# A Mamba and gated-layer kernel on eight cores: first norms in one root, a warmed TensorE, the maximum of dt on VectorE, new places for small operations

## The diff under test

The input of the first half is loaded in two parts with a semaphore for each. The first root mean square is no longer taken of the normalised rows: from the variance v, VectorE makes v * (1 + EPS) + EPS * EPS, GpSimd takes its inverse root, and VectorE makes the rows of the first norm from the input in one operation. TensorE does 24 products of the identity ahead of its first transposes. From stage 1 on VectorE makes max(x, 0) of dt. Dozens of places in the tables change, most of them by a quarter or a half of a step; of the tables the diff below shows TensorE's for the state-only stage and a part of VectorE's (`behind` is the reversed sum of dt that only the state-only stage needs).

```diff
-    "states": {"norm": 3.25, "x0": 3.75, "x1": 4, "x2": 5.25, "x3": 5.75, "conv0a": 7.25, "conv0b": 7.25,
-             "conv1a": 7.5, "conv1b": 7.5, "xdba": 8.5, "xdbb": 8.5, "dt0": 9, "dt1": 9, "dt2": 9, "dt3": 9,
-             "dtT0": 11.25, "dtT1": 12.75, "dtT2": 22.25, "dtT3": 26.5},
+    "states": {"norm": 3.25, "x0": 3.75, "x1": 4, "x2": 5.0, "x3": 5.75, "conv0a": 7.25, "conv0b": 7.25,
+             "conv1a": 7.0, "conv1b": 7.5, "xdba": 8.5, "xdbb": 8.5, "dt0": 9, "dt1": 9, "dt2": 9, "dt3": 9,
+             "dtT0": 14.25, "dtT1": 14.25, "dtT2": 22.25, "dtT3": 25.5},
...
-    "full": {"convolve": 7.25, "rest0": 10.25, "rest1": 10.25, "sum0": 12, "sum1": 12.5, "dtu0": 12.5, "dtu1": 12.5,
-             "dtu2": 12.5, "dtu3": 12.5},
-    "states": {"convolve": 7.25, "rest0": 11.25, "rest1": 11.25, "sum0": 12.5, "sum1": 12.5, "dtu0": 12.5,
-             "dtu1": 12.5, "dtu2": 12.5, "dtu3": 12.5, "behind0": 12.5, "behind1": 12.5, "behind2": 12.5,
-             "behind3": 12.5},
-    "last": {"low0": 2, "low1": 3.5, "low2": 5.5, "low3": 7.75, "low4": 8.5, "low5": 10.5, "convolve": 9.75,
-             "rest0": 12.5, "sum0": 12.75, "rest1": 13.5, "sum1": 13.5, "dtu0": 13.5, "dtu1": 14, "exact": 15.25,
-             "dtu2": 15.75, "dtu3": 15.75},
-    "first": {"diagonals0": 1, "diagonals1": 1.75, "rest1": 17.25, "sum1": 17.5, "dtu1": 17.5, "dtu2": 17.75,
-             "dtu3": 18.5},
-    "output": {"gate0": 10.75, "gate1": 12.25, "gate2": 15.5, "gate3": 17, "residual0": 19, "residual1": 19},
-    "output_last": {"gate0": 9.25, "gate1": 9.25, "gate2": 15.0},
+    "full": {"convolve": 7.25, "relu0": 9.75, "relu1": 9.75, "relu2": 9.75, "relu3": 9.75, "rest0": 10.25,
+             "rest1": 10.25, "sum0": 12, "sum1": 12.5, "dtu0": 12.5, "dtu1": 12.5, "dtu2": 12.5, "dtu3": 12.5},
+    "states": {"convolve": 7.25, "relu0": 9.75, "relu1": 9.75, "relu2": 9.75, "relu3": 11.25, "rest0": 11.25,
+             "rest1": 11.25, "sum0": 12.5, "sum1": 12.5, "dtu0": 12.5, "dtu1": 12.5, "dtu2": 12.5, "dtu3": 12.5,
+             "behind0": 15.5, "behind1": 16.5, "behind2": 19.5, "behind3": 22.5},
+    "last": {"low0": 2, "low1": 3.5, "low2": 4.5, "low3": 7.75, "low4": 8.75, "low5": 10.5, "convolve": 9.75,
+             "relu0": 12.25, "relu1": 12.25, "relu2": 12.25, "relu3": 12.25, "rest0": 12.5, "sum0": 12.75,
+             "rest1": 13.5, "sum1": 13.5, "dtu0": 13.75, "dtu1": 14, "exact": 15.5, "dtu2": 14.5, "dtu3": 16.0},
+    "first": {"diagonals0": 1, "diagonals1": 2.25, "rest1": 17.25, "sum1": 17.5, "dtu1": 17.5, "dtu2": 17.75,
+             "dtu3": 19.5},
...
@@ -131,6 +131,7 @@
 
 
 WARM_END = 100
+WARM_HEAD = 24
 
 
 def pe_conv(v):
@@ -340,7 +341,7 @@
             raw = [late.sb(f"raw{i}", [P, TOK]) for i in range(4)]
 
         consts_made = sem("consts_made")
-        x_loaded = [sem(f"x_loaded{h}") for h in range(HALVES)]
+        x_begun, x_loaded = sem("x_begun"), [sem(f"x_loaded{h}") for h in range(HALVES)]
         stats_made, mom_made, var_made, rstd_made, y_made = (
             sem(n) for n in ("stats_made", "mom_made", "var_made", "rstd_made", "y_made"))
         carry_loaded, small_loaded = sem("carry_loaded"), sem("small_loaded")
@@ -371,14 +372,14 @@
 
         ln_one_made, aneg_made, sq_made, hn_made, hnT_made, xi_made = (
             sem(f"{n}_made") for n in ("ln_one", "aneg", "sq", "hn", "hnT", "xi"))
-        conv_taken, dt_taken = sem("conv_taken"), sem("dt_taken")
+        conv_taken, abs_made, relu_made = sem("conv_taken"), sem("abs_made"), sem("relu_made")
         u_made, z_made, gate_made, xdb_made = (sem(f"{n}_made") for n in ("u", "z", "gate", "xdb"))
         e_made, one_e_made, ln_made, skip_made, decay_made, yg_made = (
             sem(f"{n}_made") for n in ("e", "one_e", "ln", "skip", "decay", "yg"))
         lost_made = sem("lost_made")
         lead_made, tail_saved, diag_made = sem("lead_made"), sem("tail_saved"), sem("diag_made")
 
-        first_rows_full, inverse_made = sem("first_rows_full"), sem("inverse_made")
+        first_rows_full = sem("first_rows_full")
         conv_done, skip_summed = sem("conv_done"), sem("skip_summed")
         rest_made, dt_made, dtu_made = sem("rest_made"), sem("dt_made"), sem("dtu_made")
         scan_done, suffix_made = sem("scan_done"), sem("suffix_made")
@@ -489,7 +490,8 @@
             elif what == "xdb":
                 engine.wait_ge(xdb_made, v + 1)
             elif what == "dt":
-                engine.wait_ge(dt_taken, 2 * (EC * v + i + 1))
+                engine.wait_ge(abs_made, EC * v + i + 1)
+                engine.wait_ge(relu_made, EC * v + i + 1)
             elif what == "dtT":
                 engine.wait_ge(dtuT_made, EC * v + i + 1)
             elif what == "z":
@@ -613,7 +615,8 @@
                 row = STATES + g * GROUP
                 sp.dma_start(*spread(c_all[g], bc_rows[v % 2][row:row + GROUP, :])).then_inc(c_loaded[g], 16)
 
-            sp.dma_start(r[0][:], tokens_view(xs(0))).then_inc(x_loaded[0], 16)
+            sp.dma_start(r[0][:, 0:NT // 2, :], tokens_view(xs(0))[:, 0:NT // 2, :]).then_inc(x_begun, 16)
+            sp.dma_start(r[0][:, NT // 2:NT, :], tokens_view(xs(0))[:, NT // 2:NT, :]).then_inc(x_loaded[0], 16)
             load_vec(0)
             load_win(0)
             sp.dma_start(carry_sb[:], carry).then_inc(carry_loaded, 16)
@@ -915,6 +918,8 @@
                             inject(u, k + 1, [n for n in range(GROUP) if INJECT_AT[n] == at])
 
             pe.wait_ge(consts_made, 2)
+            for _ in range(WARM_HEAD):
+                pe.matmul(slot[0][:, 0:P], ident[:], ident[:], start=True, stop=True)
             norm_transposes(0)
             in_projection_x(0, range(EC))
             for n in range(len(PE_CONV_FIRST)):
@@ -1059,8 +1064,9 @@
                 for c in chunks:
                     act.wait_ge(dt_full, EC * v + c + 1)
                     bias, from_dt = vec[:, V_DTBIAS + c:V_DTBIAS + c + 1], work_bank("dt", v, c)
-                    act.activation(dt[h][:, c, :], from_dt[:], ACT.Relu, bias=bias).then_inc(dt_taken, 1)
-                    act.activation(dtu[h][:, c, :], from_dt[:], ACT.Abs, bias=bias).then_inc(dt_taken, 1)
+                    if v == 0:
+                        act.activation(dt[h][:, c, :], from_dt[:], ACT.Relu, bias=bias).then_inc(relu_made, 1)
+                    act.activation(dtu[h][:, c, :], from_dt[:], ACT.Abs, bias=bias).then_inc(abs_made, 1)
 
             def take_dtT(v, c):
                 if v > 0:
@@ -1087,7 +1093,7 @@
 
             def softplus_exp(v, cs=slice(0, EC)):
                 h, n = v % 2, cs.stop - cs.start
-                act.wait_ge(dt_taken, 2 * (EC * v + cs.stop))
+                act.wait_ge(abs_made, EC * v + cs.stop)
                 act.activation(dtu[h][:, cs, :], dtu[h][:, cs, :], ACT.Exp, scale=-1.0).then_inc(e_made, n)
                 act.wait_ge(e_made, EC * v + cs.stop)
                 act.wait_ge(tail_saved, v // HALVES + 1)
@@ -1220,7 +1226,6 @@
             act.activation(ln_one[:], zeros[:, 0, 0:1], ACT.Ln, bias=1.0).then_inc(ln_one_made, 1)
             make_diag(0)
             act.preload_act_table_set("silu_and_others")
-            normalise(0)
             take_hnT(0)
             act.wait_ge(carry_loaded, 16)
             lead(0)
@@ -1253,20 +1258,26 @@
         @block.vector
         def _(dve):
             def normalise_input(h):
-                dve.wait_ge(x_loaded[h], 16)
                 for t in range(NT):
+                    if h == 0 and t == 0:
+                        dve.wait_ge(x_begun, 16)
+                    elif t == 0 or (h == 0 and t == NT // 2):
+                        dve.wait_ge(x_loaded[h], 16)
                     dve.bn_stats(stats[:, t, :], r[h][:, t, :]).then_inc(stats_made, 1)
                 for t in range(NT):
                     dve.wait_ge(stats_made, NT * h + t + 1)
                     dve.bn_aggr(mom[:, t, :], stats[:, t, :]).then_inc(mom_made, 1)
                 dve.wait_ge(mom_made, NT * (h + 1))
+                if h == 0:
+
+                    dve.tensor_scalar(msq[:], mom[:, :, 1], 1.0 + EPS, EPS * EPS, ALU.mult, ALU.add).then_inc(sq_made, NT)
                 dve.tensor_scalar(var[:], mom[:, :, 1], EPS, None, ALU.add).then_inc(var_made, 1)
+                if h == 0:
+                    dve.wait_ge(rs_made, 2)
+                    for t in range(NT):
+                        dve.tensor_scalar(hn(t), r[h][:, t, :], mom[:, t, 0:1], rs[:, t:t + 1],
+                                          ALU.subtract, ALU.mult).then_inc(hn_made, 1)
                 dve.wait_ge(rstd_made, h + 1)
-                if h == 0:
-
-                    dve.tensor_tensor(msq[:], rstd[:], rstd[:], ALU.mult).then_inc(inverse_made, 1)
-                    dve.wait_ge(inverse_made, 1)
-                    dve.tensor_tensor(sq[:], msq[:], mom[:, :, 1], ALU.mult).then_inc(sq_made, NT)
                 for t in range(NT):
```

(18 more changed lines are left out.)

## The program it belongs to

```python
# hidden_states: (4, 1024, 256), 4 layers, 16 states, 512 inner channels
def attn(x):
    h, residual = layernorm(x), None
    for i in range(4):
        residual = h if residual is None else h + residual
        hn = rmsnorm(residual, norm_w[i])
        xi, z = split(hn @ in_proj_w[i].T)
        u = silu(causal_conv(xi, conv_w[i]) + conv_b[i])
        dt_in, B, C = split(u @ x_proj_w[i].T)
        dt = softplus(dt_in @ dt_proj_w[i].T + dt_proj_b[i])
        for t in range(1024):
            s = exp(dt[t] * -exp(A_log[i])) * s + (dt[t] * u[t]) * B[t]
            y[t] = s @ C[t]
        h = ((y + u * D_param[i]) * silu(z)) @ out_proj_w[i].T
    return rmsnorm(h + residual, norm_f_w)

x = x + layernorm(attn(layernorm(x)))
x = x + layernorm(ffn(layernorm(x)))
```

## Where the time went without the edit

| | before |
|---|---|
| median of 3 runs | 1089.54 us |
| the profiled execution | 1096.56 us |
| its span (the slowest core, core 2) | 1094.8 us |
| spans of the eight cores | 1083.0 to 1094.8 us |
| busy: TensorE (PE) | 977.7 us, 89% |
| VectorE (DVE) | 845.8 us, 77% |
| ScalarE (ACT) | 778.4 us, 71% |
| GpSimd (POOL) | 597.0 us, 55% |

### One profiled run, no edit

The page is one execution under the profiler, slowest core; times in us unless marked ns, Lnnn a source line. Parts: engine busy times, 40 slices in busy tenths (PEclk is TensorE's granted clock), DMA queues, the critical chain, the costliest instruction groups (busy, mean ns, idle before and its releaser), DMA issues. The chain is left out here.

```text
span 1094.8 us, 16894 instructions; the slowest of 8 cores (1083.0 to 1094.8 us)
## 1 busy us (share of the span) xinstructions
PE 977.7 (89%) x6214; PEld 796.9 (73%) x6214; DVE 845.8 (77%) x939; ACT 778.4 (71%) x1514; POOL 597.0 (55%) x200
## 2 busy tenths in 40 slices
PE   5778989998999889998999899995879969899997
PEld 2467669866897778767987679774765558788886
DVE  3796698877978698869978798869667689985414
ACT  5976886788857985888768987684636788732431
POOL 1066568756676577745875677553865028880000
PEclk9899989999999999999999999986778869999999
DMA  6700167004520147003700455011664192176000
GB/s 194 195 1 1 4 78 216 37 1 42 148 84 1 23 98 233 1 3 40 231 2 1 43 150 160 2 8 34 204 199 137 23 204 67 31 235 188 1 1 21
DMA packets 66579, 91.41 MB, mean 83 GB/s; under 512 B 44352, under 2 KB 52800, under 8 KB 59712
## 3 DMA queue, kind: packets, MB, share of 16 engines
q1 hardware_dynamic: 62832, 78.77, 29.9%
q0 software_dynamic: 3664, 11.53, 3.6%
HBM read 87.15 MB, written 3.26 MB: 83 GB/s over the span
## 5 line engine op out<-in xcount | busy, mean ns | idle before, releaser
L1525 POOL TENSOR_TENSOR hx<-hx,c_all 128x2048 f32<-128x2048 f32 x84 | 382.1, 4551 | 73.0 <-DVE hx L1379 69.2
L819 PE MATMUL bank<-diag_b,dtuT 128*128 128x128 f32 x2048 | 259.2, 285 | 24.3 <-DVE hx L1379 12.8
L819 PEld LDWEIGHTS bank<-diag_b,dtuT 128*128 128x128 f32 x2048 | 251.5, 200 | 39.0 <-issue 26.2
L1379 DVE TENSOR_TENSOR_SCAN hx<-hx,hlast,bank 128x512 f32<-128x512 f32 x192 | 230.5, 1260 | 45.7 <-PE bank L819 34.5
L1503 POOL TENSOR_TENSOR hx<-dtu,b_all 128x2048 f32<-128x2048 f32 x31 | 145.1, 4679 | 213.1 <-DVE hx L1407 93.2
L788 PE MATMUL bank<-ident,hx 128*128 128x128 f32 x1792 | 228.6, 284 | 14.0 <-POOL hx L1525 13.8
L788 PEld LDWEIGHTS bank<-ident,hx 128*128 128x128 f32 x1792 | 212.3, 147 | 27.5 <-POOL hx L1525 19.5
L1136 ACT ACTIVATE hx<-dt,aneg 128x512 f32<-128x512 f32 x336 | 213.9, 712 | 0.1
L1379 DVE TENSOR_TENSOR_SCAN hx<-hx,bank 128x512 f32<-128x512 f32 x144 | 164.6, 1201 | 48.3 <-PE bank L819 34.1
L1084 ACT ACTIVATE scaled<-dtuT,b_columns 128x128 f32<-128x128 f32 x448 | 133.8, 391 | 0.2
L1136 ACT ACTIVATE bank<-dt,aneg 128x512 f32<-128x512 f32 x112 | 73.7, 683 | 24.7 <-DVE hx L1379 24.7
(11 more groups left out here) (151 smaller groups left out, 1304.2 us busy)
## 6 DMA issues: line engine op xcount, KB each, us to landing
c_all<-bc_rows SPq DMA_DIRECT2D x28, 1024.0 KB, 11.4
diag_b<-diag_rows SPq DMA_DIRECT2D x14, 1024.0 KB, 6.8
b_all<-bc_rows SPq DMA_DIRECT2D x8, 1024.0 KB, 18.4
c_all<-h_dram SPq DMA_DIRECT2D x8, 1024.0 KB, 9.6
h_True<-h_dram POOLq DMA_DIRECT2D x2, 4096.0 KB, 21.4
win<-w_in_dram SPq DMA_DIRECT2D x4, 1024.0 KB, 14.5
c_all<-w_dram SPq DMA_DIRECT2D x3, 1024.0 KB, 10.3
w_True<-w_dram POOLq DMA_DIRECT2D x3, 1024.0 KB, 12.8
```

What stands on the lines that cost most here:

```text
L819: i = pe.matmul(to, dtuT[:, t, c * P:(c + 1) * P], diag_b[DIAG_GROUPS.index(g)][:, n * NT + t, :], start=True, stop=True)
L1379: dve.tensor_tensor_scan(buf[:, n, :], buf[:, n, :], slot[n][:], start, ALU.mult, ALU.add).then_inc(scan_done, 1)
L1525: pool.tensor_tensor(buffer(u, k)[:], buffer(u, k)[:], c_all[g][:], ALU.mult).then_inc(hc_pool, 1)
```

## Measured

Run time went down by 0.51%.

The changed kernel takes 1082.11 us in the median against 1089.09 us, 22 executions each; the ratio is 0.9949 with a 95% interval of 0.993 to 0.9967. By the ratio that is 5.6 us less (1089.09 times 0.0051), between 3.6 and 7.6 us; the two medians lie 7.0 us apart. In the other 17 executions the changed kernel took 1079.7 to 1084.3 us, 1081.2 in the median. The kernel before took 1087.8 to 1092.5 us in 21 of its 22, 1089.1 in the median, so the difference there is 7.9 us.

A forecast was written before the change was run, and what follows sets the result against it. It took as bounds the unoverlapped head, ScalarE and TensorE around the dt projection, and VectorE before the state-only stage. Terms -5 - 6 - 3.6 + 2, about -12.5 us, gave 1077 us, range 1066 to 1086.

The forecast's parts named there:

- the new head: Head: a chain of short operations that nothing overlaps gets shorter and the first projection runs warmed; -5 us.
- one root less: Head: one root of 1.04 us, then VectorE's four subtractions end near 9.4 us instead of 11.67; about 2.3 us less.
- the warmed TensorE: Head: 24 products keep TensorE fast for most transposes and the first nine products; up to 4 us, a part lost.
- The step that gave 6 us for the maximum of dt: Full stages, around the dt projection: four 688 ns operations go from ScalarE to VectorE; 1 us for each of six stages.
- all moved places as zero: Tables: the other moved places, beyond the three scans leaving the stretch before the state-only stage, were counted as zero.
- The step on the state-only stage: Before the state-only stage VectorE is full; three of four 1198 ns operations move to later places with free time: -3.6 us.
- 2 us back for the maxima: State-only stage: the four new maxima cost some 2 us of VectorE, counted as +2.
- The other side: VectorE's order: 28 maxima between scans feeding TensorE and GpSimd, 19 us all on the path; less the head's 5, 1104 us.

## Looking back

### Why the prediction was wrong

I forecast 12.5 us less, 1077 us. Measured were 1082.1 us, 5.6 us less by the ratio (3.6 to 7.6) and 7.0 by the medians. The time lies in my range of 1066 to 1086, and the gain is about half of what I named.

**The largest cause of the measured gain is the new head, about one half of it, and that step was right in kind and near in size.** I said 2.3 us for one root less, up to 4 us for the warmed TensorE with a part lost, 5 in sum. The changed kernel reaches its first scan 5.6 us sooner (36.84 against 42.44 us). With the new head alone the cores end 4.6 and 4.2 us under the kernel before, in two series of executions, where the whole change brings 8.5: hardly anything that follows takes it back. Without the 24 warm products the way from the first transpose to the first operation on dt takes 21.1 us, with them 18.3, so the warming is 2.8 us, but only in cores that keep the fast pace: 11 of 50 lost it again, and there it is 20.9 us. From the third of the four statistics of the input to the last normalised row it is 3.9 us instead of 6.1, 2.2 us less where I said 2.3.

**The step that gave 6 us for the maximum of dt was over-sized.** I counted 1 us for each of six full stages, out of 3 us of TensorE's idle time. There are five such preparations, and with the head and the maximum alone they took 1.9 us less than with the head alone, 0.4 each. I took all moved places as zero: alone they took 1.8 us off the same stretch, and both together 4.3 (536.97 against 541.3 us). This is the other half of the gain, from two causes of which I had named one. Against the kernel before the stretch brings 3.7 us.

**The step on the state-only stage failed: it brings nothing.** I read that VectorE was full there (19.83 of 20 us), that three sums of 1.2 us leave, and that they would go "to later places with free time", -3.6 us, with 2 us back for the maxima. In fact the change moves all four sums, and the stretch that they leave takes 12.88 us instead of 16.87. But the third sum, put where GpSimd multiplies, took 5.5 us. From step 12 of the stage ahead to step 12 of the state-only stage the kernel used 106.45 us for what took 105.32 before, and at the start of the last stage its lead was 9.3 us, the same as ahead of the sums' old place. With the four sums put back together the cores ended 9.2 us under the kernel before, with the move 8.5. With the third sum one step earlier than in the changed kernel, where GpSimd idles, it took 1.2 us, the stage's fifth step came 3.7 us sooner, and the cores ended 11.0 us under the kernel before. My notion of "free time" looked at one engine. The sum has both operands in SBUF; the scans of states read one of theirs from a bank of PSUM, and their largest group took 1.24 to 1.28 us throughout with GpSimd at work for 56% of the span. The Trainium skill, page "SBUF — State Buffer", section "SBUF: two separate sides", says that VectorE's second port pair is GpSimd's as well, that an operation of VectorE with two SBUF inputs needs it against a GpSimd operation that reads SBUF, and that whichever starts first holds it to its end. By that rule the sum waits out the product and the product waits out a sum; the traces agree, with 5.51 us for a sum of 1.20, and 5.41 us for a product of 4.53 that was issued behind one.

**I also forecast a core and not the slowest of eight.** In the executions whose cores all kept their clock, the slowest core of the changed kernel lies 3.1 us above its median core (17 executions), that of the kernel before 1.5 us (8 executions on other chips). So the spread takes some 1.6 us off the 9 us of the median core. The medians of such executions differ by 7.9 us (1089.1 to 1081.2); the ratio, 5.6 us, also counts four of the changed kernel at 1092.4 to 1094.3 us.

Two things were seen to spread the cores. In 11 of 50 cores TensorE lost the fast pace again before its first projection, which costs 2.5 us there (30.3 against 27.8 us at the first operation on dt). And in the profiled execution of the result the slowest core met the same conflict in stage 7's preparation, where one product of dt and u, moved from 15.75 to 14.5, was issued 0.08 us behind a GpSimd product. In core 1:

```profile
872.18 5.01 DVE L1373 TENSOR_TENSOR dtu<-dt,uu 128x512 f32<-128x512 f32 x1
```

```profile
872.10 4.53 POOL L1526 TENSOR_TENSOR hx<-dtu,b_all 128x2048 f32<-128x2048 f32 x1 [38.00 <-DMA b_all<-bc_rows]
```

In the other seven cores the same operation took 0.69 us. Core 2, level with core 1 to 0.1 us until then, started stage 7 2.4 us sooner, and ended 1.0 us sooner. It is no single event: in the second profile of the changed kernel this product took 2.35 and 4.57 us in the two cores that kept their clock, and with the four sums together 3.3 to 4.9 us in all eight.

The other side, 28 maxima of 0.69 us all on the path, did not come: they took 0.75 us each and 20.8 us in all, and went into VectorE's idle time, mostly waits for TensorE, which fell from 90 to 42 us ahead of its two largest groups of scans.

### What to carry to other kernels

Before an operation of VectorE with both inputs in SBUF is moved into "free" time, look at GpSimd's row for that time: under a 4.5 us product a sum of 1.2 us cost 5.5, one step earlier 1.2. With several cores, forecast the slowest one: a gain that hangs on a landing time or on a lead of 0.1 us comes in most cores and is lost in one. Set the same operation of both kernels side by side in time, since the total of 9 us hid +4 and -8 in neighbouring steps. And where the ratio is wide, take the spans of the single cores over all executions: they put the whole change 4.3 us ahead of the head alone, where the two ratios (0.9943 and 1.0009) have intervals that overlap.

### What the hardware showed that I had not expected

- In the cases shown here VectorE and GpSimd ran one after another when VectorE's operation had two SBUF inputs, and the wait stands inside the duration, with no idle time and no releaser in the profile: 5.51 us for 1.20, 5.01 for 0.69, 8.23 for two of 1.20, and 6.38 for GpSimd's 4.53.
- In the head the clock column says 1.00 from 12 to 19 us in the kernel before, while the loads take 0.34 us; in a core that fell back to the slow pace it says 0.58 from 12 to 16 us. The pace at the start of a trace has to be read from the durations. The Trainium skill, page "TensorE: Matmul & The Clock Gate", section "What's actually happening", gives the slow pace of 1.2 GHz as the state in which TensorE begins and to which it returns when idle; the loads agree (0.34 us before, 0.19 us after the warm products), and so does the fall to 0.58 behind 3.25 us of standing.
- Splitting the load of the input in two issues moved the issue of all loads behind it: the small vector that ScalarE needs is issued at 1.75 us instead of 1.25. ScalarE began with it at 5.9 us in the median of the 80 cores with the split load, at 8.7 us in the worst, and at 5.3 us in the kernel before. That the split is the whole cause of this was not tried.
